# Order of the early x loads, of the second bias gather and of the last stores in a gathered matrix product

**Profile.** The page is one execution under the profiler, slowest core; times in us unless marked ns, Lnnn a source line. Parts: engine busy times, 40 slices in busy tenths (PEclk is TensorE's granted clock), DMA queues, the critical chain, the costliest instruction groups (busy, mean ns, idle before and its releaser), DMA issues.

```text
span 55.7 us, 1775 instructions
## 1 busy us (share of the span) xinstructions
PE 44.9 (81%) x598; PEld 27.9 (50%) x598; DVE 28.5 (51%) x78; ACT 25.5 (46%) x37; POOL 1.3 (2%) x11
## 2 busy tenths in 40 slices
PE   0003999999969999976999999869999999999300
PEld 0002973437625854565467655756576566656000
DVE  1805918960493854037734932396956456346400
ACT  0450070001954495459317954598845885730000
POOL 5300000000000000000000000000000000000000
PEclk9999999999999999999999999999999999999999
DMA  0689999999999999999999999999999999999851
GB/s 0 150 286 275 389 261 368 392 409 400 390 387 390 383 398 380 375 389 387 387 387 384 390 378 389 383 389 387 387 375 387 397 396 395 390 381 361 330 175 40
DMA packets 10603, 19.34 MB, mean 347 GB/s; under 512 B 1058, under 2 KB 1378, under 8 KB 10594
## 3 DMA queue, kind: packets, MB, share of 16 engines
q1 hardware_dynamic: 10226, 18.63, 91.9%
q10 hardware_dynamic: 368, 0.59, 3.6%
HBM read 21.05 MB, written 4.19 MB: 454 GB/s over the span
## 4 chain that ended last, share of the span: by engine, by line
SPq 37%; PE 28%; DMA 17%; issue 10%; DVE 2%; DVEq 0%
SPq L169 27%; PE out_ps L364 23%; DMA w_sb<-in_L_cond_W 15%; SPq L128 6%; PE xt_ps L331 4%; SPq L136 4%; DMA ids_row<-in_itok_B 2%; DVE w_sb L159 1%; DVE x_sb L308 1%; PE out_ps L342 0%; PE out_ps L350 0%; DVEq L159 0%; DVEq L157 0%
## 5 line engine op out<-in xcount | busy, mean ns | idle before, releaser
L364 PE MATMUL out_ps<-w_sb,xt_sb 128*32 128x256 f32 x512 | 31.5, 394 | 2.0 <-DVE w_sb L159 1.8
L364 PEld LDWEIGHTS out_ps<-w_sb,xt_sb 128*32 128x32 f32 x512 | 17.4, 113 | 14.3 <-issue 7.2
L206 ACT ACTIVATE w_sb<-w_sb 128x512 f32 x28 | 16.5, 624 | 9.7 <-DMA w_sb<-in_L_cond_W 7.8
L159 DVE COPY w_sb<-w_sb 128x512 f32 x28 | 11.3, 425 | 11.4 <-DMA w_sb<-in_L_cond_W 5.3
L304 DVE TENSOR_TENSOR x_sb<-out_ps,x_sb 128x512 f32<-128x512 f32 x15 | 10.3, 688 | 6.7 <-PE out_ps L364 4.6
L206 ACT ACTIVATE xt_sb<-xt_ps 128x1024 f32<-128x1024 f32 x8 | 8.2, 1026 | 11.7 <-PE xt_ps L331 10.1
L331 PE MATMUL xt_ps<-ident,x_sb 128*128 128x128 f32 x64 | 10.5, 312 | 0.0
L331 PEld LDWEIGHTS xt_ps<-ident,x_sb 128*128 128x128 f32 x64 | 8.8, 210 | 3.1 <-issue 3.0
L379 PE MATMUL out_ps<-same,counters 64*33 64x64 bf16 x1 | 0.2, 208 | 5.1 <-DVE same L268 5.1
L379 PEld LDWEIGHTS out_ps<-same,counters 64*33 64x33 bf16 x1 | 0.1, 101 | 5.1 <-issue 5.1
L206 ACT ACT_TABLE_LOAD x1 | 1.3, 1283 | 2.2 <-issue 2.2
(11 more groups left out here) (31 smaller groups left out, 5.6 us busy)
## 6 DMA issues: line engine op xcount, KB each, us to landing
w_sb<-in_L_cond_W SPq DMA_DIRECT2D x64, 256.0 KB, 6.7
x_sb<-in_x SPq DMA_DIRECT2D x7, 512.0 KB, 7.4
out<-x_sb SPq DMA_DIRECT2D x7, 512.0 KB, 6.8
x_sb<-in_x ACTq DMA_DIRECT2D x2, 256.0 KB, 2.8
out<-x_sb SPq DMA_DIRECT2D x1, 256.0 KB, 2.3
out<-x_sb SPq DMA_DIRECT2D x2, 128.0 KB, 2.9
table<-in_L_cond_b ACTq DMA_DIRECT2D x1, 64.0 KB, 3.8
ids_row<-in_itok_B SPq DMA_DIRECT2D x1, 0.0 KB
```

Source lines behind the costliest of these rows:

```text
L159: copy(matrix(g * G + b), slot(slots[b // 2])).then_inc(w_copied[mine], 1)
L206: return nc.scalar.activation(dst, src, ACT.Copy)
L364: made = nc.tensor.matmul(rows_ps(g, j)[b * M:(b + 1) * M], xt_sb[:, g // 2 % XT_RING, g % 2, j, e, b * M:(b + 1) * M], matrix(g * G + b)[ ...
```

**Starting point.**

| what | before |
|---|---|
| median time of 3 runs (lowest, highest) | 57.0 us (56.97, 57.5) |
| the profiled execution's own time | 57.52 us |
| its span | 55.7 us |
| TensorE matmul busy | 44.9 us (81%) |
| VectorE busy | 28.5 us (51%) |
| ScalarE busy | 25.5 us (46%) |
| DMA moved, mean rate | 19.34 MB, 347 GB/s |
| last addition of x ends | 52.5 us |
| issue to landing of a pair of x, median | 7.4 us |
| issue to landing of the two last stores, median | 2.9 us |

**Computes.**

```python
def _L0_cond_ref(x, cat_ids, W, b):
    selected_W = W[cat_ids]          # 64 x 256 x 256
    selected_b = b[cat_ids]          # 64 x 256
    out = jnp.einsum('bsd,bdh->bsh', x, selected_W) + selected_b[:, None, :]
    return out
x = x + _L0_cond_ref(x, itok_B_0_63, L0_cond_W, L0_cond_b)   # x: 64 x 64 x 256, float32
```

**Change tried.** Groups 2 and 3 of x (the second pair) are asked for one by one: group 2 by ScalarE behind the bias table, group 3 by SyncE behind the fourth matrix, where the whole pair was. TensorE waits for each half ahead of its own transposes. The second bias gather runs behind the first group's products instead of ahead of them. Groups 12 and 13 are stored one by one, each after its own addition.

```diff
@@ -112,7 +112,7 @@
         bias_gathered = sem("bias_gathered")
         split_step = sem("split_step")
         bias_split = sem("bias_split")
-        x_head_loaded = [sem(f"x_head_loaded{g}") for g in range(2)]
+        x_head_loaded = [sem(f"x_head_loaded{g}") for g in range(4)]
         x_loaded = [sem(f"x_loaded{m}") for m in range(PAIRS)]
         w_loaded = [sem(f"w_loaded{n}") for n in range(B)]
         w_copied = [sem("w_copied_by_act"), sem("w_copied_by_dve")]
@@ -131,6 +131,9 @@
 
         def slot(at):
             return w_sb[:, bass.ds(at, MATRIX)]
+
+        def load_x_head(eng, g):
+            eng.dma_start(x_sb[:, g].rearrange("p j d -> p (j d)"), x_dram[:, g]).then_inc(x_head_loaded[g], 16)
 
         def load_x(eng, m):
             eng.dma_start(x_sb[:, 2 * m:2 * m + 2].rearrange("p g j d -> p g (j d)"),
@@ -174,7 +177,7 @@
                 for b in range(G):
                     load_matrix(g * G + b, ids[b] * (D * H))
                 if g == 0:
-                    load_x(sp, 1)
+                    load_x_head(sp, 3)
             sp.wait_ge(source_made, 1)
             for start, end in ((DIRECT, 16), (16, 32), (32, 48), (48, 64)):
                 sources = values(sp, source_row[0:1, start:end], C * ABSENT)
@@ -186,21 +189,23 @@
                     if at == G - 1 and m + 1 < PAIRS:
                         load_x(sp, m + 1)
 
-            for m in range(PAIRS - 1):
+            for m in range(PAIRS - 2):
                 sp.wait_ge(added, 2 * m + 2)
                 sp.dma_start(out_dram[:, 2 * m:2 * m + 2], x_sb[:, 2 * m:2 * m + 2].rearrange("p g j d -> p g (j d)")).then_inc(stored, 16)
-            sp.wait_ge(added, GROUPS - 1)
-            sp.dma_start(out_dram[:, GROUPS - 2], x_sb[:, GROUPS - 2].rearrange("p j d -> p (j d)")).then_inc(stored, 16)
+            for g in range(GROUPS - 4, GROUPS - 1):
+                sp.wait_ge(added, g + 1)
+                sp.dma_start(out_dram[:, g], x_sb[:, g].rearrange("p j d -> p (j d)")).then_inc(stored, 16)
             for j in range(J):
                 sp.wait_ge(added, GROUPS + j)
                 sp.dma_start(out_dram[:, GROUPS - 1, j * D:(j + 1) * D], x_sb[:, GROUPS - 1, j]).then_inc(stored, 16)
-            sp.wait_ge(stored, 16 * (PAIRS - 1 + 1 + J))
+            sp.wait_ge(stored, 16 * (PAIRS - 2 + 3 + J))
 
         @block.scalar
         def _(act):
             for g in range(2):
-                act.dma_start(x_sb[:, g].rearrange("p j d -> p (j d)"), x_dram[:, g]).then_inc(x_head_loaded[g], 16)
+                load_x_head(act, g)
             act.dma_start(table[:, :], bias).then_inc(table_loaded, 16)
+            load_x_head(act, 2)
 
             def copy(dst, src):
                 return nc.scalar.activation(dst, src, ACT.Copy)
@@ -321,11 +326,12 @@
         def _(pe):
             def transpose_pair(m):
                 if m > 0:
-                    pe.wait_ge(x_loaded[m], 16)
                     pe.wait_ge(xt_ready, m)
                 for half in range(2):
-                    if m == 0:
-                        pe.wait_ge(x_head_loaded[half], 16)
+                    if m < 2:
+                        pe.wait_ge(x_head_loaded[2 * m + half], 16)
+                    else:
+                        pe.wait_ge(x_loaded[m], 16)
                     for j in range(J):
                         for e in range(E):
                             made = nc.tensor.transpose(xt_ps[:, half, j, e, :], x_sb[:, 2 * m + half, j, e::E], ident[:])
@@ -380,9 +386,9 @@
             pe.wait_ge(ident_made, 1)
             transpose_pair(0)
             pe.wait_ge(table_loaded, 16)
-            for n in range(BANDS):
-                gather_bias(n)
+            gather_bias(0)
             products(0, False)
+            gather_bias(1)
             transpose_pair(1)
             pe.wait_ge(own_rows_made, 1)
             pe.wait_ge(bias_split, BANDS)
```

**Outcome.** The edit cost 2.1% of the run time.

The changed kernel takes 58.58 us (median of 4 runs, 58.15 to 58.79) against 57.25 us of before (4 runs, 56.97 to 57.55). The ratio is 1.021, 95% interval 1.015 to 1.027: slower. Ratios and their intervals leave out every execution more than 1.5% above the fastest of its kernel. The span grows from 55.7 to 56.8 us.

A forecast was written before the change was run, and what follows sets the result against it. The prediction took the end to be a matrix's landing (8.30 us) plus fixed TensorE work. Its terms summed as 0.3 + 0.1 = 0.4 us gained, giving 56.6 us, range 56.0 to 57.3.

The forecast's parts named there:

- The first products begin 0.8 us earlier, as one gather leaves their way.: On TensorE, one of two bias gathers, half of 2.07 us, leaves the way; first products begin some 0.8 us earlier.
- The bias comes 0.6 us later.: Second band gathered near 12.4 us, split near 14.2, so the bias that ran at 13.62 us comes about 0.6 us later.
- The third group is 0.4 us late.: On TensorE, the later bias delays the third group by about 0.4 us.
- Later waits of 1.3 us absorb it.: TensorE's later waits for matrices, some 1.3 us of 1.8 us in all, absorb the third group's delay.
- The x halves gain 0.3 us, in the idle share of the third slice.: 256 KB of x on ScalarE's queue uses idle DMA time, 0.2 of 1.39 us; later matrices land about 0.3 us earlier.
- The stores by group gain 0.1 us.: Storing groups 12 and 13 apart empties the queue sooner before the last stores: 0.1 us, an estimate.
- The other side, 57.7 us: the extra transfer delays the first four matrices, and the late bias is not absorbed.: Strongest way to a slower kernel: both delays cost a full 1 us at the start, time 57.7 us; slower had 0.13.

**Why the prediction was wrong.**

The main cause of the slower time: the second bias gather, moved behind the first group's products, puts itself and the split of its band between the first two groups, on the path that sets the end. In the changed kernel's trace the gather takes 1.16 us there and TensorE then waits 0.89 us for the split. With the gather put back ahead of the products, and the rest of the change kept, the kernel took 57.14 us, ratio to before 0.996 (0.991 to 1.001), where the whole change has 1.021; the kernel before with the gather moved alone has 1.015 (1.005 to 1.025).

How far the delay reaches, worked out from the traces as times after the start of the first products:

| kernel | third group's products | last addition of x ends |
|---|---|---|
| before | 7.17 us | 43.3 us |
| both gathers early, x halves and stores kept | 7.27 us | 42.9 us |
| changed kernel | 9.55 us | 45.2 us |
| changed, TensorE waits for the first band's split alone | 8.45 us | 44.1 us |

Of the 1.85 us by which the last addition comes later, 1.11 go with the wait, and 0.74 stay with the gather itself and with first products of 3.64 instead of 3.36 us.

The steps of the prediction:

- *The first products begin 0.8 us earlier, as one gather leaves their way.* This failed first. They began at 9.15 us, against 9.17: TensorE was free 0.74 us earlier, but the fourth matrix landed only at 9.02 us. In the trace of before that matrix took 3.7 us to land and was there at about 8.05 us. It took 4.7 to 5.0 us in the seven traces with the x halves, but also 4.8 us with the gather moved alone, where TensorE waited 1.01 us for it. So it can be late without the halves; what makes it late there stays open.
- *The bias comes 0.6 us later.* It came 2.37 us later. 0.8 us are the gain that did not arrive; the first products took 3.64 instead of 3.36 us; and the gather took 1.16 us. The forecast's own times leave only about 0.7 us for it (products that begin 0.8 us before 9.17 and take 3.36 end at 11.7, and it has the band gathered at 12.4), though half of the two gathers' 2.07 us is 1.03. The split behind it was sized rightly: 1.8 us from the gather's end in the forecast, 1.9 measured.
- *The third group is 0.4 us late.* Its products were 2.36 us late (18.70 against 16.34).
- *Later waits of 1.3 us absorb it.* They gave back about 0.5 us (2.36 us late at the third group, 1.83 at the last addition). The waits for matrices of 0.78 and 0.60 us went, but waits of 0.38, 0.17 and 0.38 us came. The forecast took all slack of the copies to be time in which TensorE may be late, since it held the end to the landing of a matrix. But the chain that ends last now runs through TensorE from the first products on (69% of the span, 28% before), and the next fence, the changed kernel's timeline, shows that part of the waits moves with TensorE.
- *The x halves gain 0.3 us, in the idle share of the third slice.* With them alone the kernel took 57.64 us against 57.53, and the span was the same 55.7 us. No gain is seen; a tenth or two would not be. The third slice stays at 8 tenths of the DMA engines in that trace and in the changed kernel's, as before.
- *The stores by group gain 0.1 us.* This was too small. From the last addition to the end it takes 3.2 us in the traces of before, of the x halves alone and of the late gather alone, and 2.2 to 2.5 us in the traces with stores by group. It is the one part of the change that pays in the traces, and why the whole loss is 1.1 us of span there and not 1.8. The times show less of it: with the x halves and these stores, and both gathers early, the kernel took 57.14 us against 57.53, and the ratio's interval reaches 1.001.
- *The other side, 57.7 us: the extra transfer delays the first four matrices, and the late bias is not absorbed.* The late bias was the loss, with too small a price. The delay came as well: the first matrix took 4.1 to 4.6 us to land in the seven traces with the x halves, 3.2 and 3.4 in the two without. But the loss doesn't need the extra transfer: with the gather moved alone, and x asked for as before, the ratio was 1.015.

```profile
31.23 1.22 PE L337 MATMUL xt_ps<-ident,x_sb 128*128 128x128 f32 x8
...
32.54 1.03 ACT L211 ACTIVATE xt_sb<-xt_ps 128x1024 f32<-128x1024 f32 x1 [1.97 <-issue]
...
33.57 1.15 ACT L211 ACTIVATE w_sb<-w_sb 128x512 f32 x2
...
34.82 1.93 PE L370 MATMUL out_ps<-w_sb,xt_sb 128*32 128x256 f32 x32 [0.17 <-issue]
```

ScalarE sits idle for 1.97 us until TensorE has made the transposes, copies them, and only then copies matrices for the next pair's first group, for which TensorE waits. These copies follow at once, without a wait for a landing; the wait is a loop through TensorE's own work and doesn't shrink when TensorE is late.

On the queues the Trainium skill, "Trainium Kernel Development and Optimization", section Key Constraints, says that transfers asked for by different engines share the same 16 DMA engines, and that issuing from several only saves issue time. The time with the x halves alone agrees (57.64 against 57.53 us).

**What to carry to other kernels.**

Before moving work out of the way of a step, look at what that step would wait for next, and in more than one trace: here the fourth matrix was there at about 8.05 us in the trace of before, but only between 9.0 and 9.5 us in the other eight, about when both gathers would have ended. Work moved behind it takes its dependents along: follow the moved result through the other engines to its first reader, and narrow that reader's wait to the part it reads. A wait counts as slack only if its releaser doesn't itself depend on the engine that is to be late.

**What the runs showed of the hardware.**

The Trainium skill, "TensorE: Matmul & The Clock Gate", section What's actually happening, says that TensorE starts at half its clock until activity releases it, and that the number of slow matmuls varies from run to run. The durations agree (eight transposes take 1.98 us at the start and 1.22 us later), and so does the spread (with the band's split moved behind the copies, the transposes at 14 us took 1.98 us in one execution and 1.22 in another); the granted clock of these rows doesn't show the lower level. What ends the slow stretch late in some executions stays open.

The last store lands sooner after the last addition when the pair ahead of them is stored by group, even though the late gather alone leaves the DMA engines nearly idle at 51 us (15% busy) and still has a tail of 3.2 us. So the stores by group bring it, not a queue emptied earlier by a late TensorE. The last store itself is quicker: it lands 1.8 to 1.9 us after it is asked for in the six traces with stores by group, and 2.7 to 2.8 us in the three others. Part of that is the asking: it took SyncE 0.35 to 0.43 us against 0.63 to 0.99 us, and with stores by group the long one (0.74 to 1.01 us) falls on the store ahead of the last. Why one of the two takes long wasn't tried.
